# A new order of the side work between two chunks of a selective scan: one PSUM bank for u, the other for outputs and z

### What does this kernel compute?

```python
xz = jnp.einsum('bld,ed->ble', x, in_w)
u, z = jnp.split(xz, 2, axis=-1)
u = jax.nn.silu(causal_conv4(u) + conv_b)
x_dbl = jnp.einsum('bld,ed->ble', u, xproj_w)       # 16 dt, 16 B, 16 C columns
dt = jax.nn.softplus(x_dbl[..., :16] @ dt_w.T + dt_b)
h_t = exp(dt_t * A) * h_(t-1) + dt_t * B_t * u_t     # for each channel and state
y_t = sum over states of h_t * C_t, + u * D
out = (y * jax.nn.silu(z)) @ out_w.T
```

### What does the change do?

In chunks 1 to 6 u's four blocks of the next chunk all go through SIDE_A, at units 0, 5, 10 and 14 (two taps there, two in the unit behind), and ScalarE applies silu to each in a round of its own at units 5, 10, 14 and 18; the last round also takes the first z tile. SIDE_B holds the transposes of the gated y (units 0, 2, 4, 6), the output projections (8 and 11) and then the first two z tiles (13 and 19). The dt work moves back by one unit, and in all chunks the skip term u D is added at unit 3 of 16 rather than 5. Chunk 0 keeps its old order otherwise.

```diff
-SKIP_AT = 5
+SKIP_AT = 3
+HALF_TAPS = (range(0, 2), range(2, 4))
+U_AT, U_SILU_AT = (0, 5, 10, 14), (5, 10, 14, 18)
...
-                    if c + 1 < NCH and i == UNITS - 5:
+                    if c + 1 < NCH and i == UNITS - 4:
                         make_dtu(c + 1, 0)
... TensorE
-                    if i == 0:
-                        need(pe, z_ready, TB * (c + 1))
-                        transpose_gated(y, 0, SIDE_A)
-                        transpose_gated(y, 1, SIDE_B)
-                    if i == 1:
-                        pe.wait_ge(gt_copied, MI * y + 1)
-                        transpose_gated(y, 2, SIDE_A)
-                    if i == 2:
-                        pe.wait_ge(gt_copied, MI * y + 2)
-                        transpose_gated(y, 3, SIDE_B)
-                    if i == 3:
-                        out_project(y, 0, SIDE_A)
-                    if i == 4:
-                        out_project(y, 1, SIDE_B)
...
+                else:
+                    if i == 0:
+                        pe.wait_ge(z_ready, TB * (c + 1))
+                        transpose_gated(y, 0, SIDE_B)
+                    if i in (2, 4, 6):
+                        m = i // 2
+                        pe.wait_ge(gt_copied, MI * y + m)
+                        transpose_gated(y, m, SIDE_B)
+                    if i == 8:
+                        out_project(y, 0, SIDE_B)
+                    if i == 11:
+                        pe.wait_ge(resid_added, 2 * y + 1)
+                        out_project(y, 1, SIDE_B)
+                if c > 0 and x_ < NCH:
+                    for m, at in enumerate(U_AT):
+                        if i == at and m > 0:
+                            pe.wait_ge(u_ready, MI * x_ + m)
+                        if i in (at, at + 1):
+                            project_u(x_, m, SIDE_A, HALF_TAPS[i - at])
+                    if i == 13:
+                        pe.wait_ge(resid_added, 2 * (y + 1))
+                        project_z(x_, 0, SIDE_B)
+                    if i == 18:
+                        project_x(x_)
+                    if i == 19:
+                        pe.wait_ge(z_ready, TB * x_ + 1)
+                        project_z(x_, 1, SIDE_B)
+                    if i == 21:
+                        pe.wait_ge(z_ready, TB * x_ + 2)
+                        project_dt(x_, 0)
+                    if i == 25:
+                        project_dt(x_, 1)
... ScalarE
-                    if i == 2:
-                        copy_gated(y, 0, SIDE_A)
-                        copy_gated(y, 1, SIDE_B)
-                    if i == 4:
-                        copy_gated(y, 2, SIDE_A)
-                        copy_gated(y, 3, SIDE_B)
...
+                    if i in (2, 4, 6, 8):
+                        copy_gated(c - 1, i // 2 - 1, SIDE_B)
+                x_ = c + 1
+                if c > 0 and x_ < NCH:
+                    if i in U_SILU_AT:
+                        m = U_SILU_AT.index(i)
+                        silu_u(x_, m, SIDE_A)
+                        if m == MI - 1:
+                            silu_z(x_, 0, SIDE_B)
+                        exp_tables()
+                    if i == 21:
                         copy_low(x_)
-                    if i == 21:
-                        silu_z(x_, 0, SIDE_B)
-                        silu_z(x_, 1, SIDE_A)
+                        silu_z(x_, 1, SIDE_B)
                         exp_tables()
... VectorE
-                    if i == 5:
-                        add_out(c - 1, 0, SIDE_A)
-                    if i == 6:
+                    if i == 10:
+                        add_out(c - 1, 0, SIDE_B)
+                    if i == 13:
                         add_out(c - 1, 1, SIDE_B)
                 if c + 1 < NCH:
-                    if i == 23:
+                    if i == (23 if c == 0 else 24):
                         finish_dt(c + 1, 0)
```

More of the change, by code:

```diff
@@ L750, in side @@
             def side(c, i):
-                if c > 0:
-                    y = c - 1
-                    if i == 0:
-                        need(pe, z_ready, TB * (c + 1))
-                        transpose_gated(y, 0, SIDE_A)
-                        transpose_gated(y, 1, SIDE_B)
-                    if i == 1:
-                        pe.wait_ge(gt_copied, MI * y + 1)
-                        transpose_gated(y, 2, SIDE_A)
-                    if i == 2:
-                        pe.wait_ge(gt_copied, MI * y + 2)
-                        transpose_gated(y, 3, SIDE_B)
-                    if i == 3:
-                        out_project(y, 0, SIDE_A)
-                    if i == 4:
-                        out_project(y, 1, SIDE_B)
-                else:
+                y, x_ = c - 1, c + 1
+                if c == 0:
                     if i == 2:
@@ L776, in side @@
                         project_z(0, 3, SIDE_B)
-                if c + 1 < NCH:
-                    x_ = c + 1
-                    if i == 6 and c == 0:
+                    if i == 6:
                         pe.wait_ge(z_ready, TB)
                         transpose_group(3, (SIDE_A, SIDE_B))
-                    if i == 7 and c == 0:
+                    if i == 7:
                         pe.wait_ge(fold_ready, 2)
@@ L785, in side @@
                         project_u(x_, 0, SIDE_A)
[L786 to L795, removed]
+                    if i in (8, 9):
+                        project_u(x_, 1, SIDE_B, HALF_TAPS[i - 8])
                     if i == 11:
                         pe.wait_ge(u_ready, MI * x_ + 1)
-                        project_u(x_, 2, SIDE_A, range(0, 2))
-                    if i == 12:
-                        project_u(x_, 2, SIDE_A, range(2, 4))
+                    if i in (11, 12):
+                        project_u(x_, 2, SIDE_A, HALF_TAPS[i - 11])
                     if i == 13:
                         pe.wait_ge(u_ready, MI * x_ + 2)
-                        project_u(x_, 3, SIDE_B, range(0, 2))
-                    if i == 14:
-                        project_u(x_, 3, SIDE_B, range(2, 4))
+                    if i in (13, 14):
+                        project_u(x_, 3, SIDE_B, HALF_TAPS[i - 13])
                     if i == 16:
@@ L817, in side @@
                         project_dt(x_, 1)
+                else:
[30 more added lines that the diff above has]
+                        project_dt(x_, 1)
+                if x_ < NCH:
                     if i == 28:
@@ L1143, in side @@
                         exp_tables()
-                if c + 1 < NCH:
-                    x_ = c + 1
                     if i == 12:
-                        silu_u(x_, 0, SIDE_A)
-                        silu_u(x_, 1, SIDE_B)
+                        silu_u(1, 0, SIDE_A)
+                        silu_u(1, 1, SIDE_B)
                         exp_tables()
                     if i == 17:
-                        silu_u(x_, 2, SIDE_A)
-                        silu_u(x_, 3, SIDE_B)
+                        silu_u(1, 2, SIDE_A)
+                        silu_u(1, 3, SIDE_B)
                         exp_tables()
                     if i == 19:
+                        copy_low(1)
+                    if i == 21:
+                        silu_z(1, 0, SIDE_B)
+                        silu_z(1, 1, SIDE_A)
+                        exp_tables()
+                else:
+                    if i in (2, 4, 6, 8):
[7 more added lines that the diff above has]
+                            silu_z(x_, 0, SIDE_B)
+                        exp_tables()
+                    if i == 21:
                         copy_low(x_)
-                    if i == 21:
-                        silu_z(x_, 0, SIDE_B)
-                        silu_z(x_, 1, SIDE_A)
+                        silu_z(x_, 1, SIDE_B)
                         exp_tables()
-                    if i == 23:
+                if x_ < NCH:
+                    at_dt = 23 if c == 0 else 24
+                    if i == at_dt:
                         soft_exp(x_, 0)
-                    if i == 24:
+                    if i == at_dt + 1:
                         soft_log(x_, 0)
```

### What did one profiled run look like?

One profiled execution on the slowest core, in us unless ns is written; L12 is line 12 of the kernel. 1 busy time (PEld: TensorE's weight loads), 2 busy tenths in 40 slices (PEclk: granted clock), 3 DMA queues, 4 the chain that ended last, 5 costly groups with the idle time before them and its releaser, 6 DMA issues.

```text
span 1245.2 us, 13347 instructions
## 1 busy us (share of the span) xinstructions
PE 1002.9 (81%) x4502; PEld 678.8 (55%) x4502; DVE 1005.5 (81%) x1145; ACT 639.2 (51%) x1033; POOL 886.3 (71%) x418
## 2 busy tenths in 40 slices
PE   6566996897699779859967996797675688989998
PEld 6334554655464565537545654654463665666554
DVE  1767898999999999999899999989999966454231
ACT  2357575467556655755675565557543421323332
POOL 2358989888998988899898989989998823111000
PEclk9966988898799689879977997998686689999999
DMA  8013444444544444444444454454575300000011
GB/s 236 0 61 128 138 143 165 138 145 144 172 135 142 156 157 153 131 162 142 154 155 145 137 182 140 138 167 137 173 256 178 127 1 1 1 1 1 1 34 34
DMA packets 85631, 149.73 MB, mean 120 GB/s; under 512 B 11873, under 2 KB 17719, under 8 KB 85145
## 3 DMA queue, kind: packets, MB, share of 16 engines
q1 hardware_dynamic: 85180, 148.37, 36.2%
q10 hardware_dynamic: 384, 0.52, 0.1%
HBM read 146.24 MB, written 2.62 MB: 120 GB/s over the span
## 4 chain that ended last, share of the span: by engine, by line
PE 52%; DVE 17%; issue 8%; POOL 7%; ACT 5%; DMA 3%; SPq 0%; POOLq 0%; DVEq 0%; ACTq 0%
PE psum L636 15%; PE psum L703 11%; DVE psum L1381 9%; PE psum L967 4%; PE psum L679 4%; DVE state L1388 4%; PE psum L644 3%; POOL state L538 3%; DMA b_bc<-bc_scratch 3%; PE psum L893 3%; POOL state L527 2%; PE psum L869 2%; PE psum L942 2%; DVE state L1381 2%; PE psum L856 2%
## 5 line engine op out<-in xcount | busy, mean ns | idle before, releaser
L527 POOL TENSOR_TENSOR state<-dtu,b_bc 128x1024 f32<-128x1024 f32 x256 | 597.6, 2357 | 71.3 <-PE psum L703 71.2
L703 PE MATMUL psum<-ident,state 128*128 128x128 f32 x2048 | 316.8, 313 | 183.7 <-DVE state L1388 172.3
L703 PEld LDWEIGHTS psum<-ident,state 128*128 128x128 f32 x2048 | 277.9, 163 | 278.1 <-DVE state L1388 155.6
L1078 ACT ACTIVATE psum<-dt,a_neg 128x512 f32<-128x512 f32 x512 | 332.5, 682 | 186.3 <-DVE state L1388 152.3
L1381 DVE TENSOR_TENSOR_SCAN psum<-psum,state 128x512 f32<-128x512 f32 x176 | 205.3, 1212 | 20.1 <-ACT psum L1078 16.5
L1381 DVE TENSOR_TENSOR_SCAN psum<-psum,carry,state 128x512 f32<-128x512 f32 x176 | 215.8, 1272 | 5.7 <-ACT psum L1078 4.7
L1388 DVE TENSOR_TENSOR state<-psum,c_bc 128x1024 f32<-128x1024 f32 x176 | 215.3, 1223 | 5.5
L636 PE MATMUL psum<-normT,fold_w 128*128 128x512 f32 x448 | 201.5, 592 | 0.2 <-ACT normT L1004 0.2
L538 POOL TENSOR_TENSOR state<-state,c_bc 128x1024 f32<-128x1024 f32 x80 | 188.4, 2356 | 13.7 <-issue 13.7
L636 PEld LDWEIGHTS psum<-normT,fold_w 128*128 128x128 f32 x448 | 80.6, 190 | 81.5 <-issue 81.5
L1381 DVE TENSOR_TENSOR_SCAN state<-psum,carry,state 128x512 f32<-128x512 f32 x80 | 98.0, 1267 | 6.0 <-ACT psum L1078 6.0
(11 more groups left out here) (128 smaller groups left out, 1121.8 us busy)
## 6 DMA issues: line engine op xcount, KB each, us to landing
b_bc<-bc_scratch SPq DMA_DIRECT2D x256, 256.0 KB, 3.6
c_bc<-bc_scratch SPq DMA_DIRECT2D x256, 256.0 KB, 3.7
w<-in_w SPq DMA_DIRECT2D x2, 1024.0 KB, 8.0
out<-resid SPq DMA_DIRECT2D x8, 256.0 KB, 2.1
conv_bc<-in_f_conv_w SPq DMA_DIRECT2D x1, 1024.0 KB, 8.6
conv_bc<-in_b_conv_w SPq DMA_DIRECT2D x1, 1024.0 KB, 12.0
proj_w<-in_proj_w SPq DMA_DIRECT2D x1, 635.2 KB
ids<-in_ids SPq DMA_DIRECT2D x1, 512.0 KB
```

The source lines that it names most:

```text
L527: pool.tensor_tensor(state[:, n % RING, :, :], dtu_s[slot_of(c)][:, 2 * pair:2 * pair + 2, :], b_bc[:, r, :].unsqueeze(1).to_broadcast([P, ...
L703: mm = pe.matmul(y_block(t, m2), state[:, n % RING, m2, t * P:(t + 1) * P], ident[:, :], is_transpose=True, start=(opens and t % 2 == 0 an ...
L1078: act.activation(banks[:, m2, :], dt_s[slot_of(c)][:, m, :], ACT.Exp, scale=a_neg[:, d, q, m:m + 1]).then_inc(decay_ready, 1)
```

### How fast was the old version?

| what | before |
|---|---|
| median of 3 runs | 1247.61 us (1247.06 to 1247.88) |
| profiled execution: time, span | 1246.95 us, 1245.2 us |
| busy over the span: TensorE, VectorE, ScalarE, GpSimd | 81%, 81%, 51%, 71% |
| VectorE busy in each 100 us from 200 to 900 us | 93 to 96 us |
| scans in 400 to 900 us | 284, of 64 in a chunk |

### What was predicted before the run?

VectorE's scans were taken to bound the kernel from 100 to 1000 us. Six chunks at 2.2 us gave 13 us, less about 2 us for the dt addition: 11 us won, so 1236.5 us, range 1226 to 1248 (8 in 10).

### Did it help?

The edit cost 3.6% of the run time.

The change made the kernel slower: a median of 1294.98 us (1293.13 to 1297.06, 4 runs) beside 1247.74 us for the kernel before on the same chip, a ratio of 1.0357 with a 95% interval of 1.0323 to 1.0391. By the ratio that is some 45 us, by the medians 47 us. The profiled execution spans 1295.0 us; before it was 1245.2 us.

The account below looks back on a forecast made before the run.

Parts of the forecast that it names:

- VectorE's idle time is what counts: Between 100 and 1000 us VectorE is 94 to 96 per cent busy in the middle stretches; only its idle time can be won.
- 13 us to be won: Gain in the six chunks with the new order: 2.2 us a chunk from scans and gating, 13 us in all.
- 1.56 us a chunk of scans that wait behind u's silu rounds: Scan after a two-block silu round of u, waiting on ScalarE's decays: its stall of 1.56 us was to go.
- 0.65 us a chunk, half of the gating's wait: Gating's wait of 1.32 us for TensorE, behind with u's projections: about half, 0.65 us, was to go.
- The new wait of the dt addition costs about 2 us: The dt addition, now closing a short unit, was to wait anew: about 2 us off the 13 us gain.
- Silu rounds lie in ScalarE's idle time as long as TensorE is on time: Two more rounds a chunk, 31 us of table loads in all, were to fit ScalarE's idle time if TensorE is on time.
- The strongest way to the other side: Rounds at units 14, 18, 21 find TensorE late; two a chunk stall scans 1.56 us; net 9 us, 1257 us; slower 0.12.

Follow-up runs that it names:

- run 33: Not a run number: 33 us is ScalarE time added in "this run", the kernel before with two more table-load rounds in chunks 1 to 6; ratio 1.0004.

### Why was the prediction wrong?

The main cause: the change placed the work that TensorE hands to ScalarE one or two units later, and ScalarE, which must make the decays of every unit in order, stood for it and let the scans starve. The second dt projection of a chunk at unit 25 instead of 24 cost 4.0 to 4.6 us in each of six chunks, 25.9 us; the x projection at unit 18 and the z tile at 19, with the skip term between them, delayed the silu round at unit 21 and cost 4.3 to 6.0 us in each, 30.8 us. With these places and that of the first dt projection made early again (x at 17, skip at 5, dt at 20 and 24) and all else as changed, the kernel took 1242.57 us, a ratio of 0.9919 (0.9888 to 0.995) to the kernel before, where the change stood at 1.0357.

Point by point:

- **VectorE's idle time is what counts.** Right: its busy time stayed (1005.5 and 1006.1 us), and the change of its waits, 49.9 us, is the change of the span, 49.8 us, to within some 3 us of waits outside that sum.
- **13 us to be won: 1.56 us a chunk of scans that wait behind u's silu rounds, and 0.65 us a chunk, half of the gating's wait.** The second part came, and whole: the gating's waits fell from 10.9 to 1.7 us, by 9.2 us. The first did not come. Outside the scan of unit 22 the scans waited 27.7 us for decays in the changed kernel and 26.3 us before; in sum nothing was won on decays. In the kernel with the late places made early these waits were 31.9 us. ScalarE stood there up to 5.3 us for a transpose of the gated y, where it stood up to 3.6 us in the changed kernel; the skip term, put back to unit 5, ran just ahead of that transpose (2.17 us) with half a u block (3.60 us).
- **The new wait of the dt addition costs about 2 us.** This is the term that failed first: it was 24.7 us. The 2 us were for the place of the first addition (unit 24, a short unit), and the source of the additions was left out; the second one's wait was put at nothing. The dt additions' wait rose from 2.9 to 27.6 us, nearly all of it at the second one, whose own place at 27 was unchanged while its projection had moved from 24 to 25. With that line put back alone the kernel took 1269.76 us, 23.5 us less by the ratios; with that line alone moved in the kernel before, the ratio was 1.023.
- **Silu rounds lie in ScalarE's idle time as long as TensorE is on time.** The condition was right, but it was taken as met, and at unit 21 it was not. Two more rounds a chunk of loads alone, put into the kernel before, left it at a ratio of 1.0004 (0.9969 to 1.0039). The Trainium skill ("ScalarE: Activation LUTs", Rules for kernel authors) advises to group work by table set; in this run 33 us more of ScalarE time cost nothing that can be measured, in a kernel in which ScalarE was busy for only 51% of the span.
- **The strongest way to the other side: rounds at 14, 18 and 21 find TensorE late, 9 us.** The mechanism was the right one for the round at 21, but it was held the less likely way, and its size was too small: the 1.56 us of an old stall was taken as its price, and it was 5.1 us on average, since that round waits twice in a row, 3.56 us for x and 3.17 us for z.

What was missed in both: the distance between a producer and its consumer is no fixed time when it is counted in unit numbers (18 to 21 is three, 25 to 27 is two). The engines do not stand at the same unit. ScalarE comes to its side work of unit 27 as soon as unit 25 is free for new decays, and TensorE to its side work of unit 25 only after the product and the reduction of that same unit. A distance of two was therefore nothing: ScalarE asked at 553.8 us, and TensorE began at 554.26 us. A projection placed at a unit whose product GpSimd makes does not have to wait for that unit's reduction. At unit 24 it ended 2.3 us before ScalarE asked (530.06 and 532.38 us in the kernel before); at unit 25 ScalarE stood 4.29 us for it.

Mending one place also showed the next. With x and skip moved alone, the kernel took 1286.61 us: the stall at unit 22 went (44.3 to 4.7 us), and the first dt addition, hidden behind it until then, waited 3.5 to 5.1 us in each chunk instead. Only when all the hand-overs were early did the kernel come back to the time of before.

What stays open: how much the skip term alone costs at unit 3 or 5 and at 19 or 21, as it was only moved together with x; and whether the kernel with all places early gains anything, as VectorE's waits in its profiled execution (44.5 us in 100 to 1000 us) are close to those of before (45.3 us), and the runs of the kernel before beside it spread over 14 us.

### What carries over to other kernels?

In a software pipeline across engines, measure the slack of a hand-over in the trace, from the end of the producer to the time at which the consumer, in its own order, asks for it; a distance in loop indices says little when one engine runs units ahead of another. When a change moves several producers, check each one against its consumer, also where the consumer has not moved, and ask what stands in front of the producer at the new place. After a stall is mended, expect the next hand-over that it had been hiding.

### What did the runs show of the hardware that was not expected?

**A late matmul is also a slow one.** The second dt projection, the same four matmuls, took 1.98 us before and 3.78 us in the changed kernel, in each of six chunks. Columns of the two stretches of the changed kernel below: us, busy us of TensorE, its weight loads, VectorE, ScalarE, GpSimd, granted clock of TensorE, DMA share, GB/s.

```profile
541.00:552.00 11.00, 3.68 (x16) 3.28 (x16) 10.93 (x10) 6.88 (x9) 10.30 (x5) 0.69 0.28 96
554.30:558.00 3.70, 3.70 (x6) 1.16 (x5) 3.67 (x4) 0.00 (x0) 3.63 (x2) 0.50 0.48 176
```

While the projection ran, the granted clock was 0.50, the lower of the two levels (1.2 GHz), after TensorE had been busy for 3.68 of 11 us and had just stood 3.53 us for VectorE. In shorter stretches the clock was 0.50 while TensorE ran 16 matmuls (545.3 to 549.0 us), 0.96 while it stood (549.0 to 552.5 us), and 0.56 and then 0.50 when it ran again: the higher level came while nothing ran. In the kernel before, the clock was 1.00 (2.4 GHz) in the projection, from 528.1 to 530.0 us. So the projection ended 1.8 us later than at the higher level. The Trainium skill ("TensorE: Matmul & The Clock Gate", Part 1) says that the throttled state is the default and that activity releases it; the trace agrees, with 0.96 behind the 16 matmuls and 0.50 behind the 3.53 us of standing. The slower matmuls stood on the very chain that was late.

**A table load takes 1.28 us and is followed at once.** A silu began in the changed kernel at 536.43 us, 0.02 us after a load that took 1.28 us from 535.13 us. The Trainium skill ("ScalarE: Activation LUTs", What ACT_TABLE_LOAD costs) gives 1283 ns for the load, with which the trace agrees, and about 1380 ns of drain beside it, of which these rows show nothing; for this kernel a switch is 1.28 us.

**A load can stand behind the wait of its function.** In the round at unit 21 the load to silu's table began only when the z tile had come: 3.17 us of wait stand in front of the load, not behind it. In a u round of the changed kernel the load ran first, at 517.25 us, and the wait, 1.41 us, came between it and the silu at 519.94 us. Where it runs first, the load hides in the wait; at unit 21 it did not. Why the two rounds differ stays open.
